# Moving the latent keys' steps to other units in the last group of an attention kernel

## The diff under test

Steps of the latent keys' attention move to other units. The key transposes move from t = 28 to 30 with their copies from 30 to 32; the latent scores from 42 to 40, their softmax from 44, 46, 47 to 42, 44, 45; the transposes of the probabilities stand at 48 and 51 (48 and 50 before), the products at 54 and 57 (52 and 54), each copy one unit behind its step; the sum of the contexts moves from 57 to 59, the residual's bias from 59 to 60, and the output products from 60 and 62 to 61 and 63. The transposes of W_in stay where they are.

```diff
 dca_act(t):                                   # ScalarE
-if t == 46:                  # exp of the latent scores
+if t == 44:
-if t in (49, 51):            # copy pT
+if t in (49, 52):
-if t in (53, 55):            # copy out
+if t in (55, 58):
 dca_dve(t), output_dve(t):                    # VectorE
-if t == 30:                  # key blocks
+if t == 32:
-if t == 44:                  # maximum, difference
+if t == 42:
-if t == 47:                  # sum, reciprocal, multiply
+if t == 45:
-if t == 57:                  # ctxT += out, three groups
+if t == 59:
-if t == 59:                  # xb += bo
+if t == 60:
 dca_pe(t), group(g, more):                    # TensorE
-if t == 28:                  # transpose keys
+if t == 30:
-if t == 42:                  # latent scores
+if t == 40:
-if t in (48, 50):            # transpose probabilities
+if t in (48, 51):
-if t in (52, 54):            # products with the values
+if t in (54, 57):
-if t in (60, 62):
-    output((t - 60) // 2, range(NG - 1))
+if t in (61, 63):
+    output((t - 61) // 2, range(NG - 1))
```

More of the change, by code:

```diff
@@ L632, in dca_act @@
                     act.activation(d.sq, d.kd[:, 0:DM].rearrange("p (h d) -> p h d", d=HD), ACT.Square).then_inc(s["d_sq_ready"], 1)
-                if t == 46:
+                if t == 44:
                     act.wait_ge(s["d_sm_ready"], 1)
                     act.activation(d.sd, d.sd, ACT.Exp).then_inc(s["d_se_ready"], 1)
-                if t in (49, 51):
-                    i = (49, 51).index(t)
+                if t in (49, 52):
+                    i = (49, 52).index(t)
                     act.wait_ge(s["d_pT_ps"], i + 1)
                     act.activation(d.pT[:, 2 * i:2 * i + 2, :], ps_kt[0:G * NDCA, :].rearrange("p (c l) -> p c l", c=2), ACT.Copy).then_inc(s["d_pT_ready"], 1)
-                if t in (53, 55):
-                    i = (53, 55).index(t)
+                if t in (55, 58):
+                    i = (55, 58).index(t)
                     act.wait_ge(s["d_out_ps"], i + 1)
@@ L1097, in dca_pe @@
                     last.then_inc(s["d_s_ps"], 1)
-                if t in (48, 50):
-                    i = (48, 50).index(t)
+                if t in (48, 51):
+                    i = (48, 51).index(t)
                     if i == 0:
@@ L1108, in dca_pe @@
                     last.then_inc(s["d_pT_ps"], 1)
-                if t in (52, 54):
-                    i = (52, 54).index(t)
+                if t in (54, 57):
+                    i = (54, 57).index(t)
                     if i == 0:
```

## The computation

```python
y_dca, y_main = y[:, -16:, :], y[:, :-16, :]
kv_dca = (y_dca @ Wkv_dca + bkv_dca).reshape(b, 16, 2, H, HD)
k_dca, v_dca = _ln(kv_dca[:, :, 0], kn_dca_w, kn_dca_b), kv_dca[:, :, 1]
q = _ln((x @ Wq + bq).reshape(b, s1, H, HD), qn_w, qn_b)
...
ctx     = softmax(q kT / sqrt(32)) v          # 4080 keys, H = 16 heads of 32
ctx_dca = softmax(q k_dcaT / sqrt(32)) v_dca  # 16 keys
x = x + (ctx + ctx_dca) @ Wo + bo             # then mixer and feed-forward
```

## The kernel as it stood

| | |
|---|---|
| median of 3 runs | 728.71 us (726.26 to 729.26) |
| profiled execution, its own time | 722.1 us |
| its span | 720.4 us |
| TensorE busy | 653.8 us, 91% |
| VectorE, ScalarE, GpSimd busy | 498.2, 367.2, 287.6 us |
| TensorE's mean granted clock | 0.981 |
| last unit's scores end, attention ends | at 454.7, at 465.9 us of the span |

### Its profile

How to read it: one execution, slowest core, us unless ns; L and a number is a source line. 1 busy time by engine, 2 the same in 40 slices (tenths; PEclk the granted TensorE clock), 3 DMA queues, 4 the chain that set the end, 5 groups by cost and what they waited for, 6 DMA issues and landing times. The chain is left out here.

```text
span 720.4 us, 13740 instructions
## 1 busy us (share of the span) xinstructions
PE 653.8 (91%) x5261; PEld 513.1 (71%) x5261; DVE 498.2 (69%) x938; ACT 367.2 (51%) x703; POOL 287.6 (40%) x230
## 2 busy tenths in 40 slices
PE   4788789989999999999899888899799799999997
PEld 2686657866768657778565565599546689999996
DVE  5778866786667876778779972348933567777773
ACT  3375355775456764576755556137611553444440
POOL 1196177875568854878655644200001000000000
PEclk9999999999999999999999999989999899999999
DMA  9465632235232253332395441136203133343300
GB/s 265 111 223 177 132 87 61 52 77 132 57 72 60 45 138 73 73 69 49 94 224 133 118 140 46 3 149 169 77 1 81 50 122 121 121 121 121 121 1 30
DMA packets 49131, 71.97 MB, mean 100 GB/s; under 512 B 18459, under 2 KB 30155, under 8 KB 48939
## 3 DMA queue, kind: packets, MB, share of 16 engines
q1 hardware_dynamic: 43755, 64.81, 34.1%
q10 hardware_dynamic: 5312, 6.29, 3.4%
HBM read 40.69 MB, written 5.00 MB: 63 GB/s over the span
## 5 line engine op out<-in xcount | busy, mean ns | idle before, releaser
L553 POOL TENSOR_TENSOR probs_room<-probs_room 128x512 f32<-128x512 f32 x128 | 168.7, 1335 | 136.7 <-PE ps_o L1179 112.5
L759 DVE TENSOR_REDUCE row_max<-ps_m 128x1 f32<-128x512 f32 (+1 forms) x256 | 168.0, 683 | 57.0 <-PE ps_m L1130 54.8
L653 ACT ACTIVATE probs_room<-ps_e 128x512 f32<-128x512 f32 x256 | 148.9, 598 | 101.5 <-PE ps_e L1159 97.9
L1130 PE MATMUL ps_m<-k_stack,q_group 96*128 96x512 f32 (+1 forms) x256 | 111.7, 447 | 10.9 <-DVE row_max L759 7.4
L1159 PE MATMUL ps_e<-q_group,k_stack 99*128 99x256 f32 x512 | 110.1, 300 | 7.7 <-ACT probs_room L653 4.7
L1159 PEld LDWEIGHTS ps_e<-q_group,k_stack 99*128 99x128 f32 x512 | 88.4, 190 | 33.0 <-ACT probs_room L653 12.0
L520 POOL TENSOR_TENSOR k_rstd<-k_var,minus_half 128x16 f32<-128x16 f32 x32 | 96.0, 2999 | 2.5
L1130 PEld LDWEIGHTS ps_m<-k_stack,q_group 96*128 96x128 f32 x256 | 47.1, 189 | 38.0 <-DVE row_max L759 19.5
L1179 PE MATMUL ps_o<-probs_room,ones_hd 128*32 128x256 f32 x512 | 51.8, 388 | 1.0 <-POOL probs_room L553 1.0
L1019 PE MATMUL ps_kv<-w_group,ctx_T_hi 128*128 128x256 f32 x216 | 39.3, 283 | 0.1
L1169 PE MATMUL ps_o<-probs_room,v 128*32 128x256 f32 x512 | 39.0, 392 | 0.0
(11 more groups left out here) (363 smaller groups left out, 1413.6 us busy)
## 6 DMA issues: line engine op xcount, KB each, us to landing
k_stack<-k_T_hi SPq DMA_DIRECT2D x128, 128.0 KB, 2.4
k_stack<-k_T_lo SPq DMA_DIRECT2D x64, 128.0 KB, 2.4
down_rows<-L_ffn_down_proj_w SPq DMA_DIRECT2D x8, 704.0 KB, 8.0
v<-ctx SPq DMA_DIRECT2D x8, 512.0 KB, 5.5
gate_rows<-L_ffn_gate_proj_w SPq DMA_DIRECT2D x8, 512.0 KB, 4.0
up_rows<-L_ffn_up_proj_w SPq DMA_DIRECT2D x8, 512.0 KB, 5.3
x<-L_attn_W_in ACTq DMA_DIRECT2D x14, 256.0 KB, 3.5
w_scratch<-k_stack SPq DMA_DIRECT2D x1, 2048.0 KB, 8.9
```

Source lines behind the costliest of these rows:

```text
L553: pool.tensor_tensor(prs[:, pair % 2, :], probs(n * UN + 2 * j), probs(n * UN + 2 * j + 1), ALU.add).then_inc(s["pair_ready"], 1)
L653: act.activation(probs(i), ps_e[u % 2][:], ACT.Exp).then_inc(s["p_ready"], 1)
L759: dve.reduce_max(mx[:, t, kb:kb + 1], ps_m[u % 2][:, 0:keys_in(kb)], AX.X).then_inc(s["mx_ready"], 1)
L1130: pe.matmul(ps_m[u % 2][:, 0:m], qg[0:3 * HD, h, t * P:(t + 1) * P], kst[h % 2][0:3 * HD, kb * BK:kb * BK + m], start=True, stop=True).the ...
```

## Measured

Run time went up by 0.93%.

The changed kernel takes 732.12 us (median of 19 runs, 728.45 to 737.29). The kernel before takes 726.12 us (19 runs, 721.09 to 732.21; the three runs known ahead of the prediction lay in the upper half of these). The ratio is 1.0093, with a 95% interval of 1.0068 to 1.0117: slower by 0.9%, where a gain of 0.2% was forecast.

What follows compares the result with a forecast made beforehand. TensorE's order of work was taken to set the end in the last group. Gains of 1.0 and 1.4 us less losses of 0.6 and 0.4 gave 1.4 us: 727.3 us against 728.71, range 724.8 to 730.0.

Steps and rivals of the forecast that it cites:

- The ceiling: Last group's 64 units: TensorE's three stops for the latent work, 1.0, 1.5 and 1.4 us, about 3.9 us at most to gain.
- slower way: Units 58 to 60 leave TensorE behind ScalarE and the later softmax delays unit 48's scores by 1.8 us: 730.2 us.
- The stop of 1.0 us before the key transposes: TensorE at unit 28: counted as no gain, since it would stop at the turned maxima instead, waiting for VectorE.
- The key-block copies at unit 32: Copies moved to unit 32 delay a maximum, a loss of perhaps 0.4 us.
- The softmax: Normalising moved to unit 45: maxima's copy about 0.5 us later, leaving 1.0 of the 1.5 us before the first probability transposes.
- The first product: TensorE's wait before the first product with the values goes whole, three units now between copy and product: 1.4 us gained.
- The wait for the first output's copy at unit 57: Copy moves to unit 55, where ScalarE also copies W_in; TensorE's product at 57 waits, a loss of about 0.6 us.
- The want of work in units 58 to 60: Units 58 to 60 lose the output product that filled unit 60, leaving TensorE behind ScalarE; no size of its own.

## Review

### Why the prediction was wrong

The change made the kernel slower by 0.93%, in the mean 732.0 us against 726.2 (of the 55 runs of the kernel before whose clock is on record), a difference of 5.8 us. Its main cause is the move of the key transposes from unit 28 to 30 (their copies from 30 to 32). With that part alone the kernel took 731.43 us, ratio 1.0046; with that part alone undone it took 729.06 us, ratio 1.0031 against 1.0093. The small subtraction that TensorE's turned maxima wait for took 1.18 us instead of 0.16, because GpSimd's additions now started ahead of it. Of the 5.8 us, 3.8 (give or take 0.8) remain when runs with equal time at half TensorE clock are compared: these are stalls. About half of them, 1.9 us (give or take 1.0), go with the key transposes. The other 2.1 us are a lower TensorE clock: 6.4 us more at half clock in the mean (give or take 3.9; twice the shortfall of the mean granted clock from 1, times the span), at 0.32 us each by a fit over 143 runs.

Point by point, from one trace of each kernel and from the runs (a unit is one head's step over 256 keys, and the last group has 64):

- **The ceiling.** The prediction took the three waits of TensorE for the latent steps, 3.9 us, as all that could move, and even its slower way lost no more than 1.5 us. All three waits went, and 4.2 us in front of the turned maxima, 1.2 for the maxima's copy and 1.1 more for exponentials took their place.
- **The stop of 1.0 us before the key transposes, "I count as nothing", because TensorE would only stop a little later: this step failed.** That the stop would move was right. That nothing would come of it was not: it cost 1.65 us. Without the stop at unit 28 TensorE does its batch of products and sums earlier, which releases GpSimd's pair additions before VectorE has reached the small subtraction for the row maxima (L768). Before, the additions started 0.22 us after it had ended; now they run when it wants to start, and it takes 1.18 us instead of 0.16 and ends with the second of them. TensorE waits 2.71 us instead of 1.02. That is 1.1 us of delay. With GpSimd held back until the maxima were made, the subtraction took 0.16 us again and the 1.1 us were gone from the trace: shown. The runs of that kernel, at equal clock, took 1.1 us less (give or take 1.0). Another 0.55 us is the key transposes' own time. Before, they were done while VectorE was still busy with the maxima; behind the turned maxima they delay the units that follow, with GpSimd held back too. The same fits the Trainium skill, "SBUF — State Buffer", section "Who interferes with whom": a VectorE instruction with two SBUF inputs and a GpSimd instruction that reads SBUF exclude each other, and the later one waits for the whole of the other. The trace agrees: the reduction before it (L764), with one input, takes 0.17 us in the midst of the additions.
- **The key-block copies at unit 32, forecast at a loss of 0.4 us: right, 0.5.** Units 24 to 35 took 2.1 us longer in all, where the forecast had 0.4.
- **The softmax, forecast as a gain of 1.0 us, cost 0.4.** The normalising steps did come in front of the maxima's copy, whose wait grew from 0.8 to 1.2 us, where 0.5 us more was forecast. But the same exclusion struck the small subtraction a second time, at unit 45 (1.10 us), and TensorE waited 1.50 us for it. Units 44 to 48 took 1.7 us more; the wait before the first transposes gave 1.3 back. With the softmax alone put back the kernel gained 0.4 us (3.8 to 3.4 at equal clock), within its error of no change.
- **The first product, forecast at a gain of 1.4 us: right.** From unit 49 to 57 the changed kernel caught up 2.45 us, 1.05 of them the second product, which had moved behind the exponential of unit 57; the rest is 1.4 us.
- **The wait for the first output's copy at unit 57, forecast at 0.6 us: right, 0.5.** The want of work in units 58 to 60 stood only in the slower way; it cost a wait of 1.0 us for ScalarE and 0.2 for VectorE's sum. With everything from unit 48 on put back the kernel took 728.99 us, 1.0 us (give or take 1.0) less at equal clock.
- **The clock had no term at all, in the sum or in the range.** In the trace of the changed kernel the granted clock is at its lower level, 1.2 GHz, from 446.3 to 449.7 us; a batch of 16 matmuls takes 1.93 instead of 1.07 us, and with what follows 1.7 us are lost. With the key transposes moved alone the trace has it for 6.8 us from inside the new stall on; behind the same stall the changed kernel's trace has none. Where the lower clock falls differs from trace to trace, so one trace proves little. With the waits filled with matmuls that nobody reads the time at half clock fell from 42.5 to 22.5 us and the kernel took 724.32 us, ratio 0.9977, although its stalls had stayed (3.1 us from unit 24 to the end of attention). So filling waits gives clock back. That it was the new stalls which took the 6.4 us is likely and not shown: the fall of 20 us is three times as large, only 3.4 of some 50 us at half clock in the changed kernel's trace lie between unit 24 and the end of attention, and the kernel before was not tried with its own waits filled. The Trainium skill, "TensorE: Matmul & The Clock Gate", section "HAM oscillation — how this bites in real kernels", tells of such a pattern in a loop of matmuls: in the waits between bursts of matmuls TensorE falls to half clock, and the next burst starts there. The waits of its example are for DMA and take 3 to 5 us. The run with filled waits agrees that waits cost clock, here with waits of 2.7 us and less.

The slower way named in the prediction (730.2 us, though its range ended at 730.0) had the later softmax and units 58 to 60 in it; the real one began twenty units earlier. Taken by the measured terms, the sum is 2.1 (units 28 to 35) + 0.4 (softmax) - 1.4 (first product) + 0.5 + 1.2 (units 57 to 61) = 2.8 us of stalls, of 3.1 measured at full clock, and 2.1 us for the clock. What the remaining 0.3 us are stays open. How much of the extra time at half clock belongs to which part is open too: moved alone, the key transposes show 43.7 us of it, undone 37.1, but undoing everything from unit 48 on also gives 37.1, so the parts do not add.

### What to carry to other kernels

A wait that is taken from an engine releases others too: follow what that engine signals next, and see whether an operation of a third engine now starts ahead of a short one on the critical chain, above all where VectorE and GpSimd both read SBUF. Work that is done inside a wait costs nothing there, and its full time elsewhere. The slower kernel here lost 3.8 us in stalls and another 2.1 in clock, so compare runs at equal granted clock before a placement is judged. And a stretch of unavoidable waiting can be filled with matmuls nobody reads: here that took 7.8 us off, more than moving steps about did either way (whether the kernel before would gain as much was not tried).

### What the runs showed of the hardware

- A VectorE subtraction of two columns took 0.16 us, or 1.10 to 1.18 us when GpSimd's additions of 512 columns (1.26 us each) were under way. In every trace of this study with the key transposes at unit 30 and GpSimd not held back it took 1.18 us at unit 29; with them at 28, 0.16.
- The hold passes to another operation if the first is spared: with GpSimd held back until that subtraction was done, a later VectorE multiplication with two SBUF inputs took 1.52 us instead of 0.69.
- The runs of one kernel spread over 6 to 15 us, and most of that goes with the granted clock: 0.32 us for each us at half clock. At equal clock what is left has a standard deviation of 1.4 us. TensorE's waits filled with 34 matmuls that nobody reads brought the time at half clock from 42.5 to 22.5 us.
